# Embedding gathers of a recommender kernel made to wait for more finished products

**Trace summary.** One profiled execution on the slowest core, in us unless ns is written; L12 is line 12 of the kernel. 1 busy time (PEld: TensorE's weight loads), 2 busy tenths in 40 slices (PEclk: granted clock), 3 DMA queues, 4 the chain that ended last, 5 costly groups with the idle time before them and its releaser, 6 DMA issues.

```text
span 420.0 us, 12047 instructions
## 1 busy us (share of the span) xinstructions
PE 390.1 (93%) x4144; PEld 270.5 (64%) x4144; DVE 337.4 (80%) x428; ACT 320.1 (76%) x2456; POOL 267.6 (64%) x308
## 2 busy tenths in 40 slices
PE   0577899999999999999999999999999999999997
PEld 0344566656666667776776667776676676666865
DVE  0138979899999998988989988989989998798800
ACT  1166332799799988999689999797979999998213
POOL 5777777777777775666566656666666764877100
PEclk9999989999999999999999999999999999999999
DMA  8792111331111111111011111111111110000000
GB/s 268 239 324 67 27 29 27 108 99 27 30 28 27 30 28 23 24 27 21 20 23 26 28 22 27 24 24 24 24 23 25 27 24 21 0 3 2 2 2 0
DMA packets 12756, 19.17 MB, mean 46 GB/s; under 512 B 6036, under 2 KB 6296, under 8 KB 12568
## 3 DMA queue, kind: packets, MB, share of 16 engines
q0 software_dynamic: 8192, 8.40, 9.3%
q1 hardware_dynamic: 2592, 8.29, 5.6%
q10 hardware_dynamic: 1912, 1.71, 1.3%
HBM read 18.39 MB, written 0.00 MB: 44 GB/s over the span
## 4 chain that ended last, share of the span: by engine, by line
PE 68%; DVE 16%; ACT 6%; issue 4%; POOL 3%; DMA 2%; ACTq 0%; DVEq 0%
PE t_ps L570 21%; PE z_ps L642 12%; PE t_ps L600 11%; PE t_ps L587 7%; DVE prod L476 6%; PE prep_ps L657 5%; ACT prod_a L418 5%; DVE prod_a L498 4%; PE prep_ps L611 4%; DVE prod_a L517 3%; POOL raw L356 3%; PE prep_ps L704 3%; DVE zb L504 2%; PE t_ps L657 2%; DMA raw<-tbl,ids_sb 1%
## 5 line engine op out<-in xcount | busy, mean ns | idle before, releaser
L356 POOL DMA_INDIRECT raw<-tbl,ids_sb x256 | 241.6, 944 | 111.5 <-issue 51.5
L418 ACT ACTIVATE prod_a<-prod_a 128x64 f32<-128x64 f32 x1184 | 283.7, 247 | 35.6 <-DVE prod_a L533 27.1
L418 ACT ACTIVATION_READ_ACCUMULATOR prod_a<-prod_a 128x1 f32 x1184 | 228.5, 193 | 0.0
L476 DVE TENSOR_TENSOR prod<-t_ps,xt 128x1024 f32<-128x1024 f32 x128 | 154.8, 1214 | 18.1 <-PE t_ps L570 17.0
L570 PEld LDWEIGHTS t_ps<-xt,k_sb 64*128 64x128 f32 x2048 | 130.8, 191 | 35.8 <-issue 15.5
L570 PE MATMUL t_ps<-xt,k_sb 64*128 64x128 f32 x2048 | 143.8, 282 | 1.9 <-DVE prod L476 1.3
L498 DVE TENSOR_TENSOR prod_a<-t_ps,raw 128x1024 f32<-128x1024 f32 x64 | 77.8, 1216 | 21.2 <-PE t_ps L600 20.2
L517 DVE TENSOR_TENSOR prod_a<-t_ps,raw 128x768 f32<-128x768 f32 (+2 forms) x96 | 62.7, 680 | 22.8 <-PE t_ps L587 22.5
L600 PE MATMUL t_ps<-k_sb,xt 64*128 64x512 f32 x256 | 73.4, 647 | 6.7 <-DVE prod_a L533 3.4
L587 PE MATMUL t_ps<-k_sb,xt 64*128 64x384 f32 (+4 forms) x448 | 64.0, 402 | 0.7 <-ACT xt L394 0.7
L642 PE MATMUL z_ps<-prod,sel_sb 128*32 128x256 f32 x1024 | 61.9, 382 | 0.0
(11 more groups left out here) (30 smaller groups left out, 91.0 us busy)
## 6 DMA issues: line engine op xcount, KB each, us to landing
raw<-tbl,ids_sb POOLq DMA_INDIRECT x256, 2.4
k_sb<-kmat SPq DMA_DIRECT2D x4, 768.0 KB, 5.9
k_sb<-kmat SPq DMA_DIRECT2D x4, 512.0 KB, 6.7
k_sb<-kmat SPq DMA_DIRECT2D x4, 448.0 KB, 4.9
k_sb<-kmat SPq DMA_DIRECT2D x4, 256.0 KB, 6.5
w_sb<-w ACTq DMA_DIRECT2D x1, 1024.0 KB
w_sb<-w ACTq DMA_DIRECT2D x1, 512.0 KB
ids_sb<-ids SPq DMA_DIRECT2D x1, 128.0 KB, 2.4
```

The costliest lines, as they stand in the source:

```text
L356: nc.gpsimd.indirect_dma_start(raw[:, n % RING, begin:begin + EMBED], None, tables[2 * k + f], bass.IndirectOffsetOnAxis(ap=ids_sb[:, t, 2 ...
L418: last = nc.scalar.activation(product, product, ACT.Copy, accum_out=zb[:, unit[1], at:at + 1])
L476: nc.vector.tensor_tensor(prod[:, own].rearrange("p n (m b) -> p (n m) b", b=P), t_ps[:, slot].rearrange("p n (m b) -> p (n m) b", b=P), x ...
```

**Starting point.**

| | us |
|---|---|
| time, median of 3 | 421.12 (421.0 to 421.92) |
| the profiled execution's own time | 421.79 |
| its span | 420.0 |
| TensorE busy (matmul) | 390.1 (93%) |
| VectorE busy | 337.4 (80%) |
| ScalarE busy | 320.1 (76%) |
| GpSimd busy | 267.6 (64%) |
| chain that ended last | PE 68%, DVE 16%, ACT 6%, issue 4%, POOL 3%, DMA 2% |

**Computes.**

```python
# ids (1024, 32); 32 tables of 64-wide fp32 rows; kernel (64, 496, 64)
e = jnp.stack([tbl_f[ids[:, f]] for f in range(32)], axis=1)     # (1024, 32, 64)
iu, ju = jnp.triu_indices(32, k=1)                               # 496 pairs
z = jnp.einsum('bpe,fpe,bpf->bp', e[:, iu], kernel, e[:, ju])    # (1024, 496)
h = jnp.concatenate([z, dense_ctx], axis=1)                      # (1024, 512)
h = jnp.maximum(h @ W_top1 + b_top1, 0.0)
h = jnp.maximum(h @ W_top2 + b_top2, 0.0)
y = h @ W_top3
```

**Change tried.**

`gather_after` returns other counts. In the first slice, field f from 16 on waits for f - 15 units (1 to 16) where it waited for (f - 12) // 2 (2 to 9). In the second slice every field waits for 13 units more than before, field f for 13 + f. From the third slice on the extra falls by one for every six fields, from 13 to 0 at field 14 of the fifth slice; after that nothing differs.

```diff
+LATER, EASE = 13, 6
+
+
 def gather_after(t, field):
-    return (t - 1) * NU + field if t else (field - 12) // 2 if field >= 16 else 0
+    later = max(0, LATER - max(0, (t - 2) * 2 * PACKS + field) // EASE) if t else 0
+    return (t - 1) * NU + field + later if t else max(0, field - 15)
```

**Forecast.** The prediction took VectorE to set the pace from 40 to about 140 us, later TensorE; the change takes nothing off either, so its terms summed to 0 off and 0 on the path: 421.1 us, range 419.8 to 422.8.

**Effect.** The edit cost 0.56% of the run time.

The changed kernel takes 423.33 us in the median (421.65 to 425.53; one further execution on record took 426.97), against 421.28 us before the change: 1.0056 times, with a 95% interval of 1.0035 to 1.0076. It is slower by about 2 us. Its profiled execution took 423.63 us, its span is 421.8.

The account below looks back on a forecast made before the run.

Parts of the forecast that it names:

- the one gather called tight: Second slice's field 23, waiting for unit 36 instead of 23: landed at 84.7 us, transposes at 84.98, about 0.3 us to spare.
- That nothing is to be gained: Whole kernel: the change only makes gathers start later, and no transfer seen ends a wait where it acts; chance of faster 0.25.
- the row given for VectorE setting the pace: Profile row 80 to 100 us: VectorE busy 18.88 of 20.00 us, TensorE 19.31; VectorE said to set the pace from 40 us.
- The 0.94 us: Issue time of a gather, added to the median landing of 2.4 us for field 23's gather, started at about 81.4 us.
- a slow landing as its way to the slower side: Field 23 beside the weights load: landing 6.2 us, transposes at 88.5 instead of 85.0, giving 423 us; chance of slower 0.26.
- That about half of such a wait is hidden behind VectorE's units: At field 23's transposes, in the slower case: VectorE's buffered units hide about half of a 3.5 us delay.
- That from there on gathers keep up: Other fields of slices one to four: four units of lead or more, issue of 1.24 us below a unit's mean 1.6.
- The prediction's list of leads: Other fields of slices one to four keep four units or more; from the fifth slice's field 14 on nothing changes.

**Why the prediction was wrong.**

The forecast was no change, 421.1 us; the kernel became slower by 0.56%. The main cause: the later gathers reach TensorE late at two places. In the changed kernel's trace the first late gather costs 1.79 us and the second 1.52. With the weights of the output layers loaded one slice later and no extra wait from the second slice's field 24 on, both are gone and the time is that of the kernel before (1.0004 times, 0.9990 to 1.0018). Two steps failed: the landing of the one gather called tight was taken as 2.4 us and was 5.63, and the gathers behind it were said to keep up and did not.

- **That nothing is to be gained: right.** The prediction held that no wait which the change could relieve is ended by a transfer. The kernel without the two late gathers keeps the later gathers of the first slice and most of those of the second, and is not faster. Two readings beside it were loose, without effect on the sum: in the row given for VectorE setting the pace TensorE is the busier of the two (19.31 against 18.88 of 20 us), and one gather waits for less, not more (field 16 of the first slice, for one unit instead of two; it starts at 23.50 us, before at 23.52).
- **That the second slice's field 23 is the tightest gather: right for that slice, but its landing was mis-sized.** The prediction took the gather to land 0.94 + 2.4 us after its start, 0.3 us before its transposes. It took 5.63 us (79.93 to 85.56), and TensorE waited 1.72 us. The reason is the load of the output layers' weights, beside which up to 393 GB/s are moved from 80 to 84 us. With that load moved one slice on and nothing else changed, the same gather waited for the same unit, landed in 2.4 us, and TensorE did not wait for it: the stretch around it took 28.16 us, as before the change, instead of 29.95. The prediction used the median landing of the whole trace for the one gather that it knew to run beside the load, and saw the load only as a mean of 107 GB/s over 20 us. In the same trace of before, in stretches of 2 us, it reads:

```profile
82.00:84.00 2.00, 2.00 (x25) 1.63 (x25) 1.76 (x3) 1.24 (x11) 1.39 (x3) 1.00 0.91 381
84.00:86.00 2.00, 1.43 (x20) 1.06 (x18) 2.00 (x5) 2.00 (x17) 1.59 (x2) 1.00 1.02 370
```

The last two figures are the DMA engines' busy share and the GB/s. Before the change the gather of field 23 starts at 72.46 us, ahead of the load. The 0.94 us were counted twice: a gather landed in 2.45 us from its start elsewhere in the changed kernel's trace. The prediction had a slow landing as its way to the slower side, with 423 us, and gave it too small a chance. That 423 is near the measured 423.33 is luck: it holds a landing of 6.2 us and no second late gather.

- **That about half of such a wait is hidden behind VectorE's units: less was, and more was lost behind it.** Before the change TensorE waited 0.69 us for VectorE right behind these transposes, so of the 1.72 us some was hidden: the product behind them, unit 41 (a unit is one product on TensorE that VectorE works on next), started 21.88 us after unit 27 instead of 20.68, only 1.20 us later. But TensorE's granted clock fell to 0.50 (1.2 GHz) after a stretch in which it was busy 0.40 of 2.00 us. Unit 41 took 2.08 us instead of 1.13, VectorE was busy 0.88 of 2.00 us, and from the start of unit 41 to the next transposes it took 8.07 us instead of 7.48, another 0.59. So the place cost 1.79 us. That the 0.59 us are the clock's is read from these durations; no run here changes the clock alone.
- **That from there on gathers keep up, since an issue (1.24 us) is shorter than a unit (1.6 us): this step failed.** 1.6 us is the mean over the whole kernel. Between unit 46 (94.31 us) and the transposes behind unit 109 (183.79 us) of the changed kernel, 64 units took 89.5 us, 1.40 us each. The extra wait eases by one for every six fields, so there the counts grow by five units in six gathers: 5/6 of 1.40 is 1.17 us for a gather, and GpSimd needs 1.248. It starts the third slice's field 1 at 95.75 us, then issues without a pause and without catching up: 70 gathers later, at 95.75 + 70 x 1.248 = 183.1 us, comes the fifth slice's field 7, in the trace at 183.15. Its transposes were due from 183.79 on, and TensorE waited 1.30 us. Before the change that gather starts at 176.02. Two runs show that it is the backlog: with the old counts in the fourth and fifth slice the wait stayed (1.36 us, 1.0055 times before), and with the extra wait ended at the second slice's field 24 GpSimd was 2.85 us earlier at the third slice's field 1, and the wait was gone. The prediction's list of leads names the first four slices and the fifth only from field 14 on, so field 7 stood in neither part. Its lead by the counts, four units, is as small as field 23's, and said nothing, as GpSimd did not reach those counts in time.

On the first late gather the Trainium skill bears, on its page "DMA: Bandwidth & Descriptors", section "Latency and other measured facts": a transfer's fixed cost follows the memory's latency, which it puts at 0.2 us on average and 2 us at high load. By that, an estimate for a gather under load is about 2 us more; the traces agree in direction, with 3.2 us more (5.63 against 2.4). What in the load holds the gather up, no run here separates. On the clock, the Trainium skill's page "TensorE: Matmul & The Clock Gate", section "Part 1: The HAM clock gate", has two levels, 1.2 and 2.4 GHz; the trace agrees, with a granted clock of 0.50 behind the wait and 1.00 ahead of it.

Left open: the two costs of the trace add up to 3.3 us, and the timed runs show 2.05. With the second wait removed the first alone measured 0.27% (0.12 to 0.42), about 1.1 us, where traces of three executions with it show stretches 1.75 to 2.40 us longer. With the weights moved and the second wait left, the kernel measured 0.48% (0.31 to 0.64), hardly less than the changed kernel's 0.56% (0.35 to 0.76). So that the weights load makes the first gather late is shown by the traces; in time, moving it shows only where the second wait is gone (422.15 us with the load in its old place, 420.95 with it moved). Whether the size of the first wait changes between executions, as the changed kernel's wider spread (421.65 to 425.53, before 420.59 to 421.99) would suggest, was not measured by itself.

**What to carry to other kernels.**

Before a prefetch is made later, look at what else moves when it will now run: its landing is to be taken from there and not from the median, and the load from stretches as short as it is. A wait count that eases off must leave the issuing engine time to catch up: compare the easing's pace (units per transfer times the unit's duration in that very stretch) with the time of one issue. Even without counts a backlog shrinks only by what an issue is shorter than the pace at which transfers are used up: here 89.5 us for 70 gathers, 1.28 us each, against 1.248, about 2 us in all. So a backlog can show almost ninety microseconds later, at a place where the counts look generous. Stretches between instructions that all traces share give the cost of each place in one execution, where the start alone moves the whole by over 2 us; what the place costs in the median needs timed runs.

**What was unexpected of the hardware.**

A gather of 128 rows that lands in 2.45 us while 26 GB/s are moved (mean of 180 to 220 us) took 5.63 us beside a load that brought the traffic to 319 to 393 GB/s. And one wait of 1.72 us in a kernel whose TensorE was otherwise busy 93% of the time was followed by a granted clock of 0.50 and then 0.70 over the next 4 us; the second wait, 1.30 us at 184 us, was followed by none (1.00 from 180 to 220 us). The length of the wait alone does not decide it: in the kernel before, TensorE waits 1.98 us for VectorE up to 36.53 us, is busy 0.55 of the 2.00 us from 34 to 36, and its granted clock stays at 1.00 up to 40 us.
